# Second layer's squared attention run by the program of the softmax layers, and second-batch heads finished earlier in the softmax layers

**Trace summary.** The page is one execution under the profiler, slowest core; times in us unless marked ns, Lnnn a source line. Parts: engine busy times, 40 slices in busy tenths (PEclk is TensorE's granted clock), DMA queues, the critical chain, the costliest instruction groups (busy, mean ns, idle before and its releaser), DMA issues. The chain is left out here.

```text
span 1041.4 us, 15318 instructions
## 1 busy us (share of the span) xinstructions
PE 765.2 (73%) x5286; PEld 457.9 (44%) x5286; DVE 610.1 (59%) x1570; ACT 464.6 (45%) x674; POOL 342.7 (33%) x678
## 2 busy tenths in 40 slices
PE   4789776796428787999987888773678987636650
PEld 3545364534313335677773222351444534526650
DVE  6888237502775557211148888378687846647672
ACT  3367523310129953333312777623235773217661
POOL 5467346000132203000014222030145743267573
PEclk9699989899659999999986899975577999968895
DMA  8230000000000001011102210000023100426732
GB/s 292 84 95 30 2 0 1 2 0 0 1 0 2 0 1 41 11 42 40 30 0 61 75 48 1 1 1 0 0 62 83 41 2 1 131 64 149 187 103 76
DMA packets 30389, 45.81 MB, mean 44 GB/s; under 512 B 3820, under 2 KB 20204, under 8 KB 30064
## 3 DMA queue, kind: packets, MB, share of 16 engines
q1 hardware_dynamic: 28336, 40.86, 12.6%
q0 software_dynamic: 1984, 4.07, 2.1%
HBM read 34.75 MB, written 10.16 MB: 43 GB/s over the span
## 5 line engine op out<-in xcount | busy, mean ns | idle before, releaser
L1409 DVE TENSOR_REDUCE l_attn_maxes<-psum 128x1 f32<-128x512 f32 (+2 forms) x320 | 183.6, 630 | 41.9 <-PE psum L1246 26.7
L1321 ACT ACTIVATE l_attn_probs<-psum 128x1024 f32<-128x1024 f32 (+1 forms) x192 | 148.9, 817 | 55.6 <-PE psum L1261 55.1
L1242 PE MATMUL psum<-heads_kT,heads_qT 64*128 64x512 bf16 (+3 forms) x384 | 105.9, 364 | 20.3 <-DVE l_attn_maxes L1409 12.9
L138 POOL TENSOR_TENSOR rstd<-var_eps,minus_half 128x4 f32<-128x4 f32 x24 | 24.6, 1026 | 264.5 <-DVE var_eps L124 264.5
L1279 PE MATMUL psum<-l_attn_probs,l_attn_v_now 128*32 128x512 f32 (+3 forms) x768 | 86.3, 522 | 7.3 <-POOL l_attn_probs L1154 5.7
L145 PE MATMUL psum<-constants 128*128 128x256 f32 x174 | 57.4, 496 | 32.4 <-PEq L2091 11.6
L1261 PE MATMUL psum<-l_attn_q2T,heads_kT 64*128 64x512 bf16 (+3 forms) x384 | 70.7, 354 | 8.8 <-ACT l_attn_q2T L1365 4.2
L1154 POOL TENSOR_SCALAR_AFFINE_SELECT l_attn_probs<-l_attn_probs 128x256 f32<-128x256 f32 x128 | 53.5, 427 | 55.9 <-ACT l_attn_probs L1321 54.8
L2279 DVE SCALAR_TENSOR_TENSOR l_ffn_acc<-psum,l_ffn_gates,l_ffn_acc 128x128 f32<-128x128 f32 x64 | 18.0, 344 | 91.6 <-PE psum L2262 91.6
L163 ACT COPY x_normed_T<-psum 128x512 f32<-128x512 f32 x24 | 13.6, 587 | 118.0 <-PE psum L153 118.0
L2271 ACT ACTIVATE l_ffn_hT<-psum 128x1024 f32<-128x1024 f32 x32 | 32.7, 1023 | 66.6 <-PE psum L2249 66.6
(11 more groups left out here) (370 smaller groups left out, 1587.8 us busy)
## 6 DMA issues: line engine op xcount, KB each, us to landing
l_ffn_w_up<-in_l_up SPq DMA_DIRECT2D x31, 256.0 KB
l_ffn_w<-in_l_w SPq DMA_DIRECT2D x16, 256.0 KB
l_ffn_w_down<-in_l_down SPq DMA_DIRECT2D x31, 129.0 KB, 2.8
l_attn_stacks<-l_attn_split SPq DMA_DIRECT2D x18, 192.0 KB, 2.9
heads_qT<-l_attn_stacks SPq DMA_DIRECT2D x18, 192.0 KB
heads_kT<-l_attn_stacks SPq DMA_DIRECT2D x18, 192.0 KB
l_attn_stacks<-l_attn_split SPq DMA_DIRECT2D x18, 128.0 KB, 2.4
w_l_ffn<-in_l_ffn SPq DMA_DIRECT2D x1, 1474.0 KB, 13.6
```

The lines of the kernel that those rows point to most:

```text
L1242: last = pe.matmul(out, heads_of(qT, g, h // 2, half)[:, qt * P:(qt + 1) * P], heads_of(kT, g, h // 2, half)[:, 0:width], start=True, stop ...
L1321: act.activation(probs[(g * TPB + kt) % 3][:, 2 * pair:2 * pair + 2, q_from:SEQ], core.psum[:, b0:b0 + 2, 0:SEQ - q_from], ACT.Exp, scale= ...
L1409: dve.tensor_reduce(maxes[g % 2][:, qt, heads[0]:heads[-1] + 1:2], ring_bank(item)[:, 0:len(heads) * width].rearrange("p (h w) -> p h w", ...
```

**Timings so far.**

- median of 3 runs: 1042.22 us
- the profiled execution: its time, its span: 1043.14 us, 1041.4 us
- TensorE busy (matmul): 765.2 us, 73% of the span
- VectorE (DVE) busy: 610.1 us, 59%
- ScalarE (ACT) busy: 464.6 us, 45%
- GpSimd (POOL) busy: 342.7 us, 33%
- 263.4 to 311.1 us, the square layer up to its first square: 47.7 us: PE 16.91, DVE 36.71, ACT 11.04, POOL 11.06 busy, granted clock 0.61
- 320.8 to 367.4 us, five of its groups: 46.6 us: PE 36.61, DVE 24.18, ACT 42.79, POOL 11.05 busy, granted clock 1.00

**Task.**

```python
q, k, v = (x @ Wq.T + bq), (x @ Wk.T + bk), (x @ Wv.T + bv)     # 16 heads of 8 channels
q = _apply_rope(_rmsnorm(q, norm_w), cos, sin)
k = _apply_rope(_rmsnorm(k, norm_w), cos, sin)
scores = jnp.einsum('bqhd,bkhd->bhqk', q, k)
causal = jnp.tril(jnp.ones((S, S), x.dtype))
pattern = jnp.square(scores / D_HEAD) * causal
z = jnp.einsum('bhqk,bkhd->bqhd', pattern, v).reshape(B, S, D_MODEL)
return x + z @ Wo.T * SCALE
```

**Change tried.**

`self_attention_project` and `square_heads` are removed. `softmax_attention` is renamed `attention` and takes the square kind as well, with these differences for it: the biases are added by a one-row matmul; ScalarE evacuates and squares each tile from PSUM; cosine products of the first batch and the sums of squares of the second batch are made by GpSimd; there are no score maxima and no shifted queries; the output is copied by DVE. In the silu and rope layers the heads of the second batch are finished ahead of group 0, behind the first three maxima of group 1, where they were finished in three pieces inside group 0. The turn of groups 4 and 5 moves from unit 6 to unit 4 of group 0 in the softmax layers (in the square layer the turns are at unit 1 of groups 1 and 2). The rope tables and the weights' columns take the order of the softmax layers, which makes two constant tables twice as wide.

```diff
-    BEFORE_Q2, TURN_AT = 3, {(0, 6): 2, (1, 3): 3}
-    FINISH_AT = (1, 3, 5)
+    BEFORE_Q2 = 3
+    TURN_AT = {(1, 1): 2, (2, 1): 3} if cfg.kind == "square" else {(0, 4): 2, (1, 3): 3}
...
+    EVACS = 3 if SQUARE else 2
...
+        def take_cosines(pool):
+            pool.wait_ge(tabled.handle, tabled.at(3))
+            pool.wait_ge(evac.handle, evac.at(EVACS * TPB))
+            by_cosine(pool, cosines_of_first(), 0).then_inc(cosines.handle, 1)
...
+        def rotate_first(dve, link):
+            dve.wait_ge(tabled.handle, tabled.at(3))
+            across_by_sine(dve, link, 0)
+            dve.wait_ge(cosines.handle, cosines.at(1))
+            link(dve.tensor_tensor(flat[:, of(0)], cosines_of_first(), scratch[:, :], ALU.add))
+        def rotate_second(dve, link):
+            across_by_sine(dve, link, 1)
+            link(by_cosine(dve, flat[:, of(1)], 1))
+            link(dve.tensor_tensor(flat[:, of(1)], flat[:, of(1)], scratch[:, :], ALU.add))
...
+                last = pe.matmul(out, core.xnT[:, t * P:(t + 1) * P], w[:, W_QKV], start=True, stop=not SQUARE)
+                if SQUARE:
+                    last = pe.matmul(out, core.ones[0:1, :], w[0:1, 512:896], start=False, stop=True)
...
+                queries = heads_of(qT, g, pair, half) if SQUARE else q2T[g % 2][rows_of(half), pair, :]
                 last = pe.matmul(core.bank[2 + 2 * (u % 2) + half][:, 0:SEQ - q_from],
-                                 heads_of(kT, g, pair, half)[:, kt * P:(kt + 1) * P],
-                                 q2T[g % 2][rows_of(half), pair, q_from:SEQ], start=True, stop=True,
-                                 tile_position=(half * STACK, 0))
+                                 heads_of(kT, g, pair, half)[:, kt * P:(kt + 1) * P], queries[:, q_from:SEQ],
+                                 start=True, stop=True, tile_position=(half * STACK, 0))
...
+                if SQUARE:
+                    square(act, t)
+                if SQUARE and t == 5:
+                    take_root(act, 0)
...
-                if g == 0 and u in FINISH_AT:
-                    finish_heads(dve, link, 1, FINISH_AT.index(u))
+                if SQUARE and u == 1 and g > 0:
+                    copy_output(dve, g - 1)
...
+                if SQUARE:
+                    pool.wait_ge(w_sem, 16)
+                    make_tables(pool)
+                    take_cosines(pool)
+                    sum_squares(pool, link, 1, squared_late)
...
+                if SQUARE:
+                    scores_T(pe, 0, 0)
+                    second_T(pe)
...
+                if SQUARE:
+                    sum_squares(dve, link, 0, norm_in)
+                    rotate_first(dve, link)
                 for n in range(3):
                     finish_heads(dve, link, 0, n)
...
                 copy_second(dve)
-                for i in range(AHEAD):
+                if SQUARE:
+                    rotate_second(dve, link)
+                for i in range(0 if SQUARE else BEFORE_Q2):
+                    maxima(dve, 1, i)
+                for n in range(3):
+                    finish_heads(dve, link, 1, n)
+                for i in range(BEFORE_Q2, 0 if SQUARE else AHEAD):
                     maxima(dve, 1, i)
...
-        if cfg.kind == "square":
-            self_attention_project(core, cfg, w, w_sem, qk, v)
-            square_heads(core, cfg, qk, v, attn)
-        else:
-            softmax_attention(core, cfg, w, w_sem, qk, v, attn)
+        attention(core, cfg, w, w_sem, qk, v, attn)
```

More of the change, by code:

```diff
@@ L182, in __init__ @@
         self.residual_normed = residual_normed
-        self.side = 1 if kind == "square" else 2
 W_QKV, W_OUT = slice(0, 384), slice(384, 512)
[L189 to L242, removed]
-            else:
[L244 to L255, removed]
-            if cfg.kind == "square":
[L258 to L326, removed]
-                    sin = core.rope_half_sin.rearrange("p (t c) -> p t c", t=TPB)
-                    pool.tensor_tensor(tables[:, 0], core.rope_half_cos.rearrange("p (t c) -> p t c", t=TPB),
-                                       spread(norm_w, 1, TPB), ALU.mult).then_inc(tabled.handle, 1)
-                    for i in range(2):
-                        pool.tensor_tensor(tables[:, 1, :, i::2], sin[:, :, i::2],
-                                           spread(norm_w[:, 1 - i::2], 1, TPB), ALU.mult).then_inc(tabled.handle, 1)
-            @block.vector
-            def _(dve):
-                norm_vector(core, dve)
-                link = Chain(dve, chain)
-                if cfg.kind == "square":
-                    dve.wait_ge(w_sem, 16)
-                for b in range(BATCH):
-                    if cfg.kind == "square":
-                        add_biases(dve, b)
-                    dve.wait_ge(evac.handle, evac.at(2 * TPB * (b + 1)))
-                    if cfg.kind in ("silu", "square"):
-                        sum_squares(dve, link, b)
-                    if cfg.kind in ("square", "rope"):
-                        rotate(dve, link, b)
-                if cfg.kind in ("silu", "square"):
-                    for b in range(BATCH):
-                        scale_heads(dve, link, b)
-                counts["chain"] = link.count
-    norm_close(core)
-    proj.close(TILES)
-    evac.close(2 * TILES)
-    if cfg.kind in ("silu", "square"):
-        norm_in.close(BATCH)
-        norm_out.close(BATCH)
-    if cfg.kind == "square":
-        squared.close(BATCH)
-        tabled.close(3)
-    chain.close(counts["chain"])
@@ L887, in softmax_attention @@
     SLOW = cfg.kind != "plain"
+    SQUARE = cfg.kind == "square"
+    NORMED = cfg.kind in ("silu", "square")
+    tabled, cosines = sig("sa_tabled"), sig("sa_cosines")
+    EVACS = 3 if SQUARE else 2
     E = GH
@@ L905, in softmax_attention @@
         kT, qT = core.kT, core.qT
-        q2T = [sbuf(f"q2T{i}", [P, 2, SEQ], BF16) for i in range(2)]
-        maxes = [sbuf(f"maxes{i}", [P, TPB, GH]) for i in range(2)]
-        shift_rest = sbuf("shift_rest", [P, TPB, GH])
+        if SQUARE:
+            tables = sbuf("tables", [P, 2, TPB, P])
+        else:
+            q2T = [sbuf(f"q2T{i}", [P, 2, SEQ], BF16) for i in range(2)]
+            maxes = [sbuf(f"maxes{i}", [P, TPB, GH]) for i in range(2)]
+            shift_rest = sbuf("shift_rest", [P, TPB, GH])
         probs = [sbuf(f"probs{i}", [P, GH, SEQ]) for i in range(3)]
@@ L930, in ring_order @@
         def ring_order():
-            order = [("scores", 0, i) for i in range(S)] + [("k", 1, 0), ("q", 1, 0)]
-            order += [("scores", 1, i) for i in range(BEFORE_Q2)] + [("q2", 0, 0)]
-            order += [("scores", 1, i) for i in range(BEFORE_Q2, AHEAD)]
+            order = [("k", 1, 0), ("q", 1, 0)]
+            if not SQUARE:
+                order = [("scores", 0, i) for i in range(S)] + order
+                order += [("scores", 1, i) for i in range(BEFORE_Q2)] + [("q2", 0, 0)]
+                order += [("scores", 1, i) for i in range(BEFORE_Q2, AHEAD)]
             for g in range(GROUPS):
@@ L941, in ring_order @@
                         order.append(("out", g - 1, 0))
-                    if u == 6 and g < LAST:
+                    if u == 6 and g < LAST and not SQUARE:
                         order.append(("q2", g + 1, 0))
@@ L1024, in softmax_attention, with squares_of, make_tables @@
         flat = qk[:, :, :, :].rearrange("p a t c -> p (a t c)")
+        def squares_of(b):
+            return probs[1 + b][:, :, :].rearrange("p h s -> p (h s)")[:, 0:TPB * 2 * P]
+        def make_tables(pool):
+            weight = w[:, 896:1024]
+            turned, sin = [a.rearrange("p t (m r e) -> p t m r e", r=2, e=E) for a in
+                           (tables[:, 1], core.rope_half_sin.rearrange("p (t c) -> p t c", t=TPB))]
+            pool.tensor_tensor(tables[:, 0], core.rope_half_cos.rearrange("p (t c) -> p t c", t=TPB),
+                               spread(weight, 1, TPB), ALU.mult).then_inc(tabled.handle, 1)
+            by_pair = weight.rearrange("p (m r e) -> p m r e", r=2, e=E)
+            for i in range(2):
+                pool.tensor_tensor(turned[:, :, :, i, :], sin[:, :, :, i, :], spread(by_pair[:, :, 1 - i, :], 1, TPB),
+                                   ALU.mult).then_inc(tabled.handle, 1)
         def sum_squares(engine, link, b, done):
-            engine.wait_ge(evac.handle, evac.at(2 * TPB * (b + 1)))
-            room = probs[2][:, :, :].rearrange("p h s -> p (h s)")[:, 0:TPB * 2 * P] if b else scratch[:, :]
+            engine.wait_ge(evac.handle, evac.at(EVACS * TPB * (b + 1)))
+            room = squares_of(b) if b or SQUARE else scratch[:, :]
             squares = by_channel(room)
             total = factor[:, few_of(b)].rearrange("p (x e) -> p x e", e=E)
-            link(engine.tensor_tensor(room, flat[:, of(b)], flat[:, of(b)], ALU.mult))
+            if not SQUARE:
+                link(engine.tensor_tensor(room, flat[:, of(b)], flat[:, of(b)], ALU.mult))
```

(79 more changed lines are left out.)

519 lines of the change are left out of this document (64 added, 455 removed).

**Effect.** The kernel now needs 2.7% less time.

The changed kernel takes 1014.84 us (median of 4 runs, 1011.49 to 1018.38) beside 1042.3 us for the kernel before: a ratio of 0.9731, 95% interval 0.9688 to 0.9774. The execution that was profiled took 1011.49 us and has a span of 1009.8 us, so it is the quickest of the four; in its trace 31.6 us of span are gone beside the trace of before, in the medians 27.5.

A forecast was written before the change was run, and what follows sets the result against it. The square layer was taken as bound first by DVE finishing both batches' heads, then by ScalarE's squaring and copying. Savings of 17 + 13 + 3 = 33 us took 1042 to 1009 us, range 996 to 1022.

The forecast's parts named there:

- 17 us up to the square layer's first square: Square layer's beginning: only the first batch precedes group 0, so the first square comes after 31 us instead of 47.7.
- 13 us net in its groups: Square layer's groups: 16 us from six faster groups, 1 us on groups 6 and 7, about 4 us given back.
- 3 us in the softmax layers: Two softmax layers: about 3 us of head finishing leaves group 0, worth perhaps 1.5 us in each.
- about 5 us: Square layer's beginning: estimate for bias matmuls, rotation, the root's correction and 1 us for first scores, added to 25.7 us.
- 25.7 us from norm to queries' copy: Silu layer's time, 7.74 to 33.5, taken as the base for the square layer's time to its first square.
- forecast 6.7: Square layer: about 6.7 us a group once key and query copies become DMA and DVE copies the output; 2.7 saved each.
- ScalarE sets the pace, since it squares and copies the turned keys and queries: Old square layer after its first square: ScalarE's squaring and copying set about 9.4 us a group.
- nothing left to copy, 7.16 us: Old square layer's group 6, with no turned keys or queries left to copy, takes 7.16 us.
- 2 us for splitting groups 4 to 7: Square layer's groups: turning and splitting for groups 4 to 7 gives back about 2 us.
- 2 us of waiting for the second batch at group 1: Square layer, group 1: TensorE waits for the second batch's heads, giving back 2 us.
- idle 2.62 us of DVE: Softmax layers: DVE idles 2.62 us before the shifted queries; about 3 us of head finishing moves there.
- The strongest way to a slower kernel: Square layer: laid-out stacks of groups 2 to 7 land 12 us late for three pairs, about 1045 us; slower overall 0.03.

The follow-up runs named there:

- whole old chain put back: Changed kernel with sixteen transposes, ScalarE's three copies and their mutual waits back in square groups 0 to 5, output copy on ScalarE in all groups: 1023.22 us.

**Why the prediction was nearly right, and what in it was not.**

The prediction was 1009 us with a range of 996 to 1022; measured were 1014.8. It summed three gains: 17 us up to the square layer's first square, 13 us net in its groups, 3 us in the softmax layers. In the traces they measured 15.6, 11.3 and, with the third layer, 6.0 us; the first two were overstated and the third understated, so the sum of 33 came nearer to the 31.6 us of the traces than its terms did.

**The main cause is the square layer, 26.9 us of a change of 31.6 us in the profiled executions.** Its first group no longer waits for the heads of the second batch, and its groups no longer carry the copies on ScalarE and the transposes on TensorE: with the heads put back ahead of the first group the layer took 5.0 us more, with copies and transposes put back 9.9 us more. With only the softmax layers' part of the change the kernel still took 1038.7 us beside 1040.5. Inside the square layer there are two gains.

**An earlier first square: 15.6 us, where 17 were said.** The first square comes 32.1 us behind the norm, not 47.7. With both batches' heads finished first, as the old program did, it came 8.4 us later. The other 7.2 us come by subtraction, and no run isolates them. The trace of before has several candidates: six memsets of the keys' zeroed halves, one after the other from 301.3 to 305.0 us, the turning and copying of two groups where now one is enough, and the evacuation and products of DVE that ScalarE and GpSimd now share. The forecast put "about 5 us" on top of the silu layer's 25.7 us from norm to queries' copy, for the biases, the rotation, the root and the first scores. The 25.7 starts from a row 0.6 us behind the norm's first one (7.74 for 7.15 us), so it should have been 26.3; 5.8 us came on top of it. The eight bias matmuls alone account for 5.5: without them the first square came 26.65 us behind the norm. They make a tile of the projection take 1.68 us where it takes 0.68. So the estimate was nearly right in its size, by luck in its make-up, as the other three items together added about 0.3 us (26.65 beside 26.3).

**A faster group: 11.3 us, where 13 were said.** The size of the pace was nearly right (6.4 us a group, forecast 6.7, before 9.4). The step "ScalarE sets the pace, since it squares and copies the turned keys and queries" was right for the larger part and incomplete. ScalarE was busy for 42.79 of 46.6 us in five old groups. Its three copies put back alone gave 7.73 us a group, with ScalarE busy for 7.7 of them, and copies, transposes, their waits and the output's copy together gave 8.40, with ScalarE busy for 8.25. So 2.0 of the 3.0 us that a group gained are shown to be this work, most of it ScalarE's, and 1.0 us is not isolated. What the step left out is that ScalarE stops being the limit once the copies are gone: at 6.4 us it is idle for 1.3 us a group, and TensorE's sixteen transposes put back alone gave 7.38 us. There the two engines wait for each other, and part of whatever is added to one goes into the gaps. Groups 6 and 7 of the old kernel, from which the forecast read "nothing left to copy, 7.16 us", had lost the transposes together with the copies, and could not tell the two apart. The whole old chain put back made the square layer 9.9 us longer.

**What the groups give back: 6.7 us, where 4 were said.** The gain before these losses was 18 us for the 17 forecast, which is why the net gain still came near its 13. The forecast had 2 us for splitting groups 4 to 7 and 2 us of waiting for the second batch at group 1. Against eight groups of 6.4 us, the 57.9 us from the first square to the last square's end hold 6.7 us more. Group 0 has 3.3 of them (9.7 us). TensorE's turn did come right after the heads were finished (302.4 and 303.2 us), so no wait of 2 us arose there, but group 0 was late for another reason: while DVE worked on those heads, GpSimd's masks went from 0.42 to 1.1 us each, and TensorE waited 2.2 us for masks. With the heads finished beforehand it waited 0.2 us and group 0 took 6.9 us. Of the 2.8 us between the two about 0.8 go with the granted clock, which was 0.75 in group 0 of the changed kernel and 1.00 in the other. Groups 1 and 2 hold the splitting of groups 4 to 7: with the second batch finished beforehand they took 7.4 us each at a granted clock of 1.00, 1.0 more than the later ones, which is the forecast's 2 us. In the changed kernel they took 16.4 us together at a granted clock of 0.84, 1.6 us more. Leaving the second batch for later is worth 5.0 us in this stage, not the 8.4 by which the first square moves. The 3.3 us between are 2.8 in group 0 and 1.6 in groups 1 and 2, less 1.1 in the end of the stage, where the run with the heads first had a granted clock of 0.80 and the changed kernel 1.00. The 0.8 us in group 0, the 1.6 and the 1.1 thus go along with the granted clock and may differ in another execution.

**The softmax layers: 3 us said, 5.8 us by the stages of the trace, 3.9 (1.5 to 6.2) by the ratio of that part alone.** The idle 2.62 us of DVE were filled as forecast; with this part alone the first layer gained 1.9 us and the fourth 3.2, twice the 1.5 expected. The mis-sized term is the worth of work taken off DVE in group 0. It was put at half its length and came out at about two thirds in the first layer (1.9 of 3.0 us of head finishing) and more than four fifths in the fourth (3.2 of about 3.8 us of rotation). The third layer, which got only the earlier turn, gained 0.6 us, so the turn is the lesser part.

**Between 31.6 us in the trace and 27.5 us in the medians.** The last feed-forward, whose instructions the change does not touch, took 143.0 us before and 146.7 after. It took 143.5, 146.1, 145.7, 143.0, 146.7 and 142.7 us in the six experiments, among them 142.7 with nearly the whole change in place. So kernels with the change have both 143 and 147 us there, and the 3.6 us are taken to be variation between executions and no effect of the change. What makes the 4.1 us between trace and medians is only that the profiled execution of the changed kernel was its quickest, 3.4 us under its median, and that of before 0.8 us above its own; which stages the other executions were longer in is not known.

The strongest way to a slower kernel was that the stacks laid out by DMA come late. They did not: in the changed kernel the waits of ScalarE inside groups 3 to 7, which all use laid-out stacks, are for scores and under 0.6 us each. In group 2, which uses them too, one wait reached 2.11 us, and TensorE's rows there (granted clock 0.68) name no DMA as what they waited for.

**What to carry to other kernels.**

In a loop in which two engines feed each other through two buffers, the busier one sets the pace only while it has no gaps: once it has, work added to either engine lengthens the loop, and by part of its length. Put work back on each alone, then on both, and look at the idle time before naming a cause (here +1.3, +1.0 and +2.0 us a group). When work is moved off the path to run beside another stage, look at whom it disturbs there; here 3.3 of 8.4 us were given back, about 2 of them because TensorE waited for GpSimd's masks, which were slow beside DVE's late work. Adding a bias by a one-row matmul can cost more TensorE time than the product itself (here 1.0 us a tile beside 0.68), and where TensorE sets the pace of an evacuation it is on the path (here 5.5 us at the first square, 4.3 us in the whole layer).

**What the runs showed of the hardware.**

GpSimd's mask of 128x256 f32 took 1.1 us instead of 0.41, and its copy of the values 1.27 instead of 0.29, while DVE ran operations on two SBUF tensors; a mask at 294.26 us, beside DVE's copies out of PSUM, took 0.42. GpSimd was not the only one to be slowed: DVE's two additions in the sum of squares took 3.18 us in all beside GpSimd's cosine product, where two of the same shape took 1.15 us in the silu layer of the kernel before. The Trainium skill, SBUF — State Buffer, section "Who interferes with whom", says that a VectorE operation with both inputs in SBUF contends with GpSimd's reads and that the later of the two waits; these rows agree in kind.

The one-row matmul that adds the biases takes as long as the product over 128 rows, and makes that one slower too. In the kernel before, with 128x384 f32 products alone and a granted clock of 1.00, sixteen instructions took 5.40 us, 0.68 us a tile; with the bias matmuls left out of the changed kernel they took 5.40 us again. After, at a granted clock of 1.00 as well, each product and each bias keeps the next one 0.83 to 0.85 us away, 1.68 us a tile. The timeline of TensorE after:

```profile
267.30 0.91 PE L593 MATMUL psum<-w_l_attn,ones 1*128 1x384 f32 x2
268.13 0.91 PE L591 MATMUL psum<-w_l_attn,x_normed_T 128*128 128x384 f32 x2
268.98 0.91 PE L593 MATMUL psum<-w_l_attn,ones 1*128 1x384 f32 x2
```

So the slower product comes with the bias matmuls; by what mechanism was not tried.

Two score matmuls over 64 rows each, in the two halves of the array, took 0.39 us for 512 columns, and one pair over 128 rows 0.60 us, at a granted clock of 1.00. First the pair of the kernel before, then one of the run with the whole old chain put back, which keeps the changed kernel's scores:

```profile
327.56 0.60 PE L572 MATMUL psum<-l_attn_qT,l_attn_kT 128*128 128x512 bf16 x2
```

```profile
329.64 0.39 PE L686 MATMUL psum<-heads_qT,heads_kT 64*128 64x512 bf16 x2
```

The Trainium skill, TensorE: Matmul & The Clock Gate, section "Part 3: Packing small matmuls — row/col tiling", says that matmuls at distinct row positions run at the same time; the two durations agree with it.
